# Last attention: order of VectorE's query and key evacuations against the second row maximum and the first copy of transposes

## What was changed

In the last attention VectorE no longer evacuates Q and the first K block at sub-step 0, between the first row maximum and the first copy of transposes. It does so at sub-step 1 behind the second row maximum. Its order was: maximum 0, Q, K0, copy 0, maximum 1, K1. It is now: maximum 0, copy 0, maximum 1, Q, K0, K1. No instruction is added or removed, and the other engines' streams are untouched.

```diff
             for m in uses[i, part] + (uses[i, 0] if part else []):
                 k = order[m][0]
                 late = n == 0 and k == "K" and m in uses[i, 0]
-                if runs(AUX_WINDOW[k], u) and late == (m not in uses[i, part]):
+                later = n == 3 and i == 0
+                if runs(AUX_WINDOW[k], u) and not later and late == (m not in uses[i, part]):
                     evacuate(u, j, par, m)
...
                 if n == 1 and i == 0 and par == 0 and runs((0, UNITS - 2), u):
                     sum_squares(j)
+                if n == 3 and i == 1 and runs(W_N, u):
+                    for m in uses[0, 0]:
+                        evacuate(u, j, par, m)
                 evacuate_part(u, j, par, i, 0)
```

## The computation

```python
B, S, K = (4, 512, 512)          # here 32, 100, 361
xn = rmsnorm(x, gq)
kvn = rmsnorm(kv, gkv)
q = (xn @ wq.T).reshape(B, S, NUM_HEADS, HEAD_DIM)
k = (kvn @ wk.T).reshape(B, K, NUM_HEADS, HEAD_DIM)
v = (kvn @ wv.T).reshape(B, K, NUM_HEADS, HEAD_DIM)
scale = HEAD_DIM ** (-0.5)
scores = jnp.einsum('bshd,bkhd->bhsk', q, k) * scale
attn = jax.nn.softmax(scores, axis=-1)
o = jnp.einsum('bhsk,bkhd->bshd', attn, v).reshape(B, S, D_MODEL)
out = o @ wo.T + bo
return xn + out
```

## Where the time went without the edit

| | |
|---|---|
| time before, median of 3 | 5643.67 us (5638.56 to 5653.84) |
| profiled execution | 5652.87 us, span 5651.1 us |
| PE busy in the whole span | 5100.3 us (90%) |
| DVE busy | 3698.4 us (65%) |
| ACT busy | 3249.5 us (58%) |
| POOL busy | 1165.1 us (21%) |
| last attention, 4700 to 5600 us: PE, DVE, ACT busy | 839.50, 534.44, 563.36 us of 900 |
| granted clock over the whole execution | 0.964 |

### Its profile

One profiled execution on the slowest core, in us unless ns is written; L12 is line 12 of the kernel. 1 busy time (PEld: TensorE's weight loads), 2 busy tenths in 40 slices (PEclk: granted clock), 3 DMA queues, 4 the chain that ended last, 5 costly groups with the idle time before them and its releaser, 6 DMA issues. The chain is left out here.

```text
span 5651.1 us, 129864 instructions
## 1 busy us (share of the span) xinstructions
PE 5100.3 (90%) x38469; PEld 4723.0 (84%) x38469; DVE 3698.4 (65%) x10523; ACT 3249.5 (58%) x9089; POOL 1165.1 (21%) x836
## 2 busy tenths in 40 slices
PE   6999999999999786999997979999997989999999
PEld 4878888888878686888887869999997978898898
DVE  4666666666666564677766657878786656555555
ACT  3666666666666453444444457777774346666665
POOL 2333333333333100112110012222220000000000
PEclk7999999999999897999998989999998989999999
DMA  3333333333333312222222132222221111111111
GB/s 109 106 101 105 104 106 101 105 103 106 104 106 103 106 39 60 64 66 63 64 66 57 46 92 73 74 74 73 77 70 47 39 44 40 46 40 42 42 42 32
DMA packets 335041, 414.66 MB, mean 73 GB/s; under 512 B 109382, under 2 KB 318401, under 8 KB 334913
## 3 DMA queue, kind: packets, MB, share of 16 engines
q1 hardware_dynamic: 332912, 408.77, 25.9%
q10 hardware_dynamic: 2000, 4.26, 0.2%
HBM read 234.19 MB, written 127.56 MB: 64 GB/s over the span
## 5 line engine op out<-in xcount | busy, mean ns | idle before, releaser
L470 PE MATMUL a_ps<-a_values,a_probsT 121*100 121x64 f32 (+2 forms) x10240 | 1182.1, 245 | 95.8 <-DVE a_probsT L674 77.3
L470 PEld LDWEIGHTS a_ps<-a_values,a_probsT 121*100 121x100 f32 (+1 forms) x10240 | 1099.0, 169 | 189.0 <-DVE a_probsT L674 107.3
L800 ACT ACTIVATE a_scores<-a_scores,a_expbias 100x361 f32<-100x361 f32 (+1 forms) x2048 | 1115.2, 546 | 178.4 <-DVE a_expbias L667 96.6
L455 PE MATMUL a_ps<-w_ident,a_scores 100*121 100x100 f32 (+1 forms) x5120 | 860.3, 266 | 6.1 <-ACT a_scores L800 3.2
L455 PEld LDWEIGHTS a_ps<-w_ident,a_scores 100*121 100x121 f32 (+1 forms) x5120 | 779.8, 186 | 36.7 <-ACT a_scores L800 20.6
L653 DVE CUSTOM_DVE_ANT_0 a_scores<-a_ps,a_mask 100x361 f32<-100x361 f32 x1024 | 543.7, 531 | 253.3 <-PE a_ps L439 206.5
L976 POOL TENSOR_TENSOR a_src_lo<-a_src,a_src_hi 128x724 fp32r<-128x724 f32 (+1 forms) x128 | 192.9, 1507 | 2002.2 <-ACT a_src_hi L905 2001.8
L911 ACT COPY a_probsT<-a_ps 121x300 f32<-121x300 f32 (+1 forms) x1024 | 374.1, 365 | 398.1 <-PE a_ps L455 393.6
L961 POOL TENSOR_TENSOR a_scores<-a_scores,w_cmask 100x1444 f32<-100x1444 f32 x128 | 386.0, 3015 | 946.5 <-DMA a_scores<-relpos_skew 944.7
L674 DVE COPY a_probsT<-a_ps 121x300 f32<-121x300 f32 (+1 forms) x1024 | 422.4, 412 | 225.0 <-PE a_ps L455 224.9
L316 PE MATMUL a_ps<-a_src_hi,w_wk_hi 128*128 128x362 f32 x896 | 332.9, 372 | 164.3 <-DVE a_kstack L604 137.4
(11 more groups left out here) (249 smaller groups left out, 12396.9 us busy)
## 6 DMA issues: line engine op xcount, KB each, us to landing
relpos_skew<-a_relpos SPq DMA_DIRECT2D x128, 718.8 KB
a_scores<-relpos_skew SPq DMA_DIRECT2D x128, 564.1 KB
a_src<-in_ctxT SPq DMA_DIRECT2D x96, 361.0 KB, 3.3
a_rope_swapped<-a_rope_raw SPq DMA_DIRECT2D x512, 50.0 KB
a_ctx_v<-in_ctxT SPq DMA_DIRECT2D x64, 361.0 KB, 3.1
a_rope_kswapped<-a_rope_kraw SPq DMA_DIRECT2D x256, 50.0 KB
a_rope_kswapped<-a_rope_kraw SPq DMA_DIRECT2D x256, 45.1 KB
attn_out<-a_yout SPq DMA_DIRECT2D x96, 100.0 KB
```

What stands on the lines that cost most here:

```text
L455: mm = pe.transpose(ptb[i % 2][0:cn, t * T:(t + 1) * T], S[wpar][:, i, c0:c0 + cn], W["ident"][0:T, 0:T])
L470: mm = pe.matmul(out, PT[i % 2][0:cn, t * T:(t + 1) * T], v, start=(t == 0), stop=(t == last))
L800: act.activation(s, s, ACT.Exp, bias=nb[wpar][:, i:i + 1], scale=1.0, accum_out=sums[wpar][:, i:i + 1]).then_inc(probs.sem, 1)
```

## A guess before measuring

TensorE was taken as the bound of the last attention, busy 839.50 of 900 us. A gain of 0.8 us in each of 62 units gives 50 us, so 5644 less 50 is 5594 us, range 5578 to 5620.

## Measured

Run time went down by 0.68%.

The changed kernel takes 5605.64 us (5599.96 to 5612.69, five runs) against 5643.67 us before (5638.56 to 5659.34, five runs too): ratio 0.9932, 95% interval 0.9918 to 0.9945. That is 38 us less, where 50 were forecast. The profiled execution took 5605.64 us, its span is 5603.9 us.

What follows compares the result with a forecast made beforehand.

Steps and rivals of the forecast that it cites:

- The wait for the copy goes entirely: Last attention, TensorE's first product with the values: its wait for VectorE's copy, 1.01 us a unit, would vanish.
- The values projection will wait for the queries' bank, some tenths: Last attention: projection ready at about 5213.2 waits until about 5213.55 for the queries' evacuation, instead of starting at 5214.36.
- A unit gains about 0.8 us: Last attention: each unit shortens by about 0.8 us, not the whole 1.1 to 1.3; 50 us over 62 units.
- The granted clock: I see nothing in the rows that calls for it: Last attention, rival: fewer pauses throttle TensorE from 0.98 to 0.91, costing about 65 us, near 5660; slower by over 0.3%: 0.02.

Runs made afterwards that it cites:

- The kernel with the longest wait: Against the kernel before, only the evacuations moved behind the second maximum, with the copy of the first transposes still behind them: 5914.89 us, ratio 1.0465.
- with a wait of 0.96 us in front of the values projection: Against the changed kernel, the values projection put in the PSUM bank of the first key block instead of that of the queries: 5616.59 us, ratio 0.9952.

## Looking back

### Why the prediction was right, and what it left out

**The outcome and its cause.** The kernel went from 5643.67 to 5605.64 us, 38 us less, because TensorE no longer waits about 1 us in each of the last attention's units (64 half batches) for VectorE's copy of the first transposes. That shortens a unit at full clock from 15.66 to 14.61 us, 65 us in 62 units. It did not become 65 us because TensorE's granted clock then fell more often: 27 stretches of 3.4 us at 1.2 GHz, which cost 1.48 us each, 40 us, in place of 8 at 1.15 us, 9 us, and one of 20.5 us at the start of the stage, some 9 us by an estimate from its first two units. The last attention as a whole, from its first to its last exponent bias, went from 997.8 to 955.8 us in the two traces, 42 us less, so 23 of the 65 us were given back there; against the medians it is 27.

**"The wait for the copy goes entirely": right, and shown.** It stood at 51.6 us in 51 units of the trace before and does not stand in the trace after. With only the evacuations moved behind the second maximum, and the copy still behind them, the kernel took 5914.89 us, more than before; with only the copy ahead it took 5560.61 us, less than with the whole change. The gain is the copy's place alone.

**"The values projection will wait for the queries' bank, some tenths": right.** Its weight loads wait 0.34 us, 17.4 us in 52 units. This half of the change is a cost. With the evacuations between the copy and the second maximum this wait is gone, a unit is 0.28 us shorter, and the kernel is 52 us faster than the change as made, run beside it: 17 us of it from this wait and the rest from 4 low stretches instead of 29.

**"A unit gains about 0.8 us": too small.** It gained 1.05. The estimate put the end of the queries' evacuation 3.1 us behind the start of the unit's first transposes (5213.5 less 5210.40); the trace of the changed kernel has it at 2.94 (5208.04 and 1.49, less 5206.59). That is 0.16 of the missing 0.25 us. The values projection itself gave some 0.06 more: its first weight load starts 0.97 us earlier in the unit, and the transposes behind it 1.03 (5210.88 less 5206.59 instead of 5215.72 less 5210.40, by their weight loads).

**"The granted clock: I see nothing in the rows that calls for it": this step failed.** The forecast named a lower granted clock as its strongest rival (0.91 instead of 0.98, and then 5660 us), and gave it no part in the sum. The granted clock of the stage went from 0.98 to 0.95. The two errors, 15 us too little gain and some 23 to 27 us of clock left out, partly offset each other, so that 50 us forecast and 38 measured look closer than the reasoning was. That is luck.

The reason given for the rival, that fewer pauses bring more throttling, doesn't hold either. The matmuls of the changed kernel are never more than 0.04 us apart in the stage, and the weight loads wait 0.34 us a unit; it has 27 low stretches in one trace and 29 in another. With two products more in each unit and the same wait it has 7, with four more 45, and with only the copy ahead, where no wait is left at all, 4. What can give such counts is the length of the unit, if it is held against something regular in time. In the changed kernel a pair of units with one low stretch takes 30.7 us, and the next stretch comes at the same place of the next pair, for the rest of the stage. Units of 14.3 or 15.05 us showed no such beat. Those of 15.4 to 15.55 us fell into one with each single unit, at 17.07 us. This is a reading of the counts and not shown: no run kept the length and changed something else, the added products changed the work and the length at once, and the one forecast made from it for a second length (12 stretches or fewer, for four products more) failed. Shown is that neither the waits nor the amount of work, nor the length by itself, orders the counts. What makes the clock fall, and why these stretches of 3.4 us nearly always begin 0.5 to 0.9 us into a unit, stays open.

The Trainium skill (TensorE: Matmul & The Clock Gate, Why this matters for your kernels) advises to leave no long idle gaps between bursts of matmuls, so that the clock does not drop. The gaps that the page warns of are longer than any in this stage. The kernel with the longest wait, 1.88 us instead of 1.07, goes the page's way: many of its units in a row ran at 0.56, and it lost some 220 us by the clock beside 49 by the wait itself; but its units were longer too, so the wait is not shown to be the cause. The changed kernel doesn't go that way: it has no gap between matmuls over 0.04 us, and drops 27 times.

### What to carry to other kernels

An evacuation queued on a helper engine ahead of a copy that the bounding engine needs costs what it lasts, less the slack; put the copy first and everything else in order of when its bank is wanted back. Check each reordered item on its own, since here one half of the change gained and the other half lost. In a periodic stage read the time per period at full clock apart from the count of low-clock stretches. Here 0.44 us more in each unit gave back some 30 us of clock, and 0.43 us more again cost some 60, so a change of a few tenths of a microsecond per period could not be priced by its work alone. Where low stretches come back in every period or every second one, try a small second change of the period: here one cost 27 us of work and gave as much back.

### What the hardware showed unexpectedly

- In the changed kernel TensorE fell to 1.2 GHz in stretches of 3.4 us with no idle time over 0.04 us before them. What it did before was the end of a unit: scores, transposes and products of 16 columns, back to back. Each stretch of this length began 0.5 to 0.9 us into a unit, in all kernels but the one with the long pause.
- The count of stretches over the length of a unit at full clock: 14.33 us 4 (only the copy ahead), 14.61 us 27 and 29 (the change as made), 15.05 us 7 (with two products more), 15.23 us 5 (with a wait of 0.96 us in front of the values projection), 15.48 us 45 (with four products more), 15.66 us 8 and one longer (the kernel before).
- With the wait for the copy at 1.88 us, units of 27.4 us at a granted clock of 0.56 followed each other, against 16.45 us at full clock, and the stage came out of this state and fell into it again several times.
- The trace shows each f32 matmul of the values projection as two records, 0.11 us apart. The program has six of them in a unit, the trace twelve; a repeated one cost 0.22 us of the unit.
